# Second-half K projection moved into the first attention half of a transformer layer

## The diff under test

In every block of the first half eight extra matmuls, one in each of its first eight steps, compute one 128 x 512 tile of the second half's K in the PSUM bank that this block doesn't use. DVE casts it to bf16 at the end of the block, and a DMA writes it to a scratch tensor in HBM, because `kf` is still being read. The K weights come in eight slices of 128 columns, one for every four blocks, cast by DVE. After the half, four DMAs of 1 MB load the scratch into `kf`, ahead of the V weights on the same queue; the transposes of the second sweep wait for them. The K call of `p4_sweep` is gone. DMA semaphores can now be reused through a `slot`, and a wait on one takes its latest count.

```diff
+        kstage4 = view(poolD, 20480, F32, [128, 8, 128])
+        wkvh = [view(poolD, 14336, BF16, [128, 8, 128]),
+                view(poolD, 16384, BF16, [128, 8, 128])]
+        kevac2 = [view(poolD, 24576, BF16, [128, 512]),
+                  view(poolD, 25600, BF16, [128, 512])]
...
                 b.wait("tensor", "V", sweep_state["snapV"])
+                if half == 1:
+                    b.wait("tensor", kfload[ktloc // 4], 16)
...
+                    hc, tb2 = kblk[0] // 4, kblk[0] % 4
+                    idle_bk = 4 + (1 - p % 2)
+                    if half == 0 and tb2 == 0:
+                        b.wait("sync", "V", kcast[hc - 1] if hc > 0 else p1_done["V"])
+                        kdd = b.dma(kstage4[:, :, :],
+                                    w_src2[:, :, D + hc * 128: D + (hc + 1) * 128],
+                                    slot="wk")
+                        b.wait("vector", kdd, 16)
+                        b.wait("vector", "T", kwT[hc % 2])
+                        kcast[hc] = b.op("vector", lambda e, o=wkvh[hc % 2][:, :, :],
+                                         s=kstage4[:, :, :]: e.tensor_copy(o, s),
+                                         inc="V")
...
                         emit_eg(idx, fences[idx])
                         if idx + 3 < nk:
                             fences[idx + 3] = emit_qk(idx + 3)
+                        if half == 0 and idx < 8:
+                            b.wait("tensor", "V", kcast[hc])
+                            if idx == 0:
+                                b.wait("tensor", "V", av_free[idle_bk])
+                            b.op("tensor", lambda e, o=bank(idle_bk),
+                                 l=wkvh[hc % 2][:, idx, :],
+                                 r=lnxh[1][:, idx, tb2 * 512:(tb2 + 1) * 512],
+                                 st=(idx == 0), sp=(idx == 7):
+                                 e.matmul(o, l, r, skip_group_check=True, start=st,
+                                          stop=sp), inc="T")
                         emit_av(idx)
                     av_done = b.cnt["T"]
                     b.wait("vector", "T", tfence())
+                    if half == 0:
+                        if ke_dma[kblk[0] % 2]:
+                            b.wait("vector", ke_dma[kblk[0] % 2], 16)
+                        kv = b.op("vector", lambda e, o=kevac2[kblk[0] % 2][:, :],
+                                  s=bank(idle_bk): e.tensor_copy(o, s), inc="V")
+                        av_free[idle_bk] = kv
+                        b.wait("sync", "V", kv)
+                        ke_dma[kblk[0] % 2] = b.dma(
+                            kf2_d[:, hc, tb2 * 512:(tb2 + 1) * 512],
+                            kevac2[kblk[0] % 2][:, :], slot=f"ke{kblk[0] % 2}")
+                        if tb2 == 3:
+                            kwT[hc % 2] = b.cnt["T"]
+                        kblk[0] += 1
...
-        p4_sweep(D, is_v=False)
+        b.wait("sync", ke_dma[0], 16)
+        b.wait("sync", ke_dma[1], 16)
+        for i in range(4):
+            kfload.append(b.dma(kf[:, :, 512 * i:512 * (i + 1)],
+                                kf2_d[:, :, 512 * i:512 * (i + 1)]))
+        b.wait("vector", ke_dma[0], 16)
+        b.wait("vector", ke_dma[1], 16)
         p4_sweep(2 * D, is_v=True)
```

More of the change, by code:

```diff
@@ L66, in op, with _dma_on @@
         return self.cnt[inc]
-    def _dma_on(self, queue, dst, src):
+    def _dma_on(self, queue, dst, src, slot=None):
         key = f"dma{self.dma_n}"
-        assert self.dma_n < self.N_DMA_SEMS, "DMA sem pool exhausted"
-        h = self.dma_sems[self.dma_n]
+        self.dma_n += 1
+        if not hasattr(self, "dma_slots"):
+            self.dma_slots = {}
+        if slot is None:
+            slot = key
+        if slot not in self.dma_slots:
+            assert len(self.dma_slots) < self.N_DMA_SEMS, "DMA sem pool exhausted"
+            self.dma_slots[slot] = [self.dma_sems[len(self.dma_slots)], 0]
+        ent = self.dma_slots[slot]
+        ent[1] += 16
+        h = ent[0]
         self.sem_handles[key] = h
-        self.cnt[key] = 16
-        self.dma_n += 1
+        self.cnt[key] = ent[1]
         for e_ in self.ENGINES:
@@ L79, in _dma_on, with dma, dma2 @@
         return key
[L81 to L85, removed]
+    def dma(self, dst, src, slot=None):
+        return self._dma_on("sync", dst, src, slot)
+    def dma2(self, dst, src, slot=None):
+        return self._dma_on("scalar", dst, src, slot)
     def wait(self, eng, sem, val):
@@ L89, in wait @@
             return
+        if sem.startswith("dma"):
+            val = self.cnt[sem]
         assert val <= self.cnt[sem], f"{eng} waits future {sem}={val} (now {self.cnt[sem]})"
@@ L145, in build_program @@
     y_out = nc.dram_tensor("y", [OWNT, D], F32, kind="ExternalOutput").ap()
+    kf2_d = nc.dram_tensor("kf2scratch", [128, NP, 2048], BF16, kind="Internal").ap()
     dump_specs = {
@@ L661, in kts_of @@
             return list(range(lo, min(8 * c + 8, hi)))
+        kblk = [0]
+        kcast = {}
+        kwT = [0, 0]
+        ke_dma = {0: 0, 1: 0}
+        kfload = []
         def emit_attention(half):
             b.wait("tensor", "V", b.cnt["V"])
+            if half == 0:
+                b.wait("sync", "T", p1_done["T"])
+            else:
+                for k in kfload:
+                    b.wait("tensor", k, 16)
             for c in range(4):
```

## The program it belongs to

```python
x = x + attn(layernorm(x), W_attn, W_proj)     # causal; the weights of a row are polymax, not softmax
x = x + ffn(layernorm(x), U1, V1, b1, U2, V2, b2)   # low rank 256, d_ff 4096, gelu

def polymax(s):          # elementwise, so no row maximum and no row sum
    pos = s * s + 1      # s > 0
    lin = 1 - 0.01 * s   # -100 <= s <= 0
    return (pos if s > 0 else lin) / 1000
```

## Baseline

| what | value |
|---|---|
| median time | 2114.48 us (2113.83 to 2115.12) |
| profiled execution | 2109.3 us |
| span of its slowest core | 2107.8 us |
| PE busy | 1294.1 us (61%) |
| DVE busy | 1257.6 us (60%) |
| ACT busy | 760.6 us (36%) |
| mean granted TensorE clock | 0.726 |

### One profiled run, no edit

The page is one execution under the profiler, slowest core; times in us unless marked ns, Lnnn a source line. Parts: engine busy times, 40 slices in busy tenths (PEclk is TensorE's granted clock), DMA queues, the critical chain, the costliest instruction groups (busy, mean ns, idle before and its releaser), DMA issues.

```text
span 2107.8 us, 22620 instructions; the slowest of 8 cores (2093.5 to 2107.8 us)
## 1 busy us (share of the span) xinstructions
PE 1294.1 (61%) x6880; PEld 467.3 (22%) x6880; DVE 1257.6 (60%) x2171; ACT 760.6 (36%) x1074; POOL 0.2 (0%) x4
## 2 busy tenths in 40 slices
PE   3423285578667777767672927666775461467886
PEld 0001042243222221111110413322221220023332
DVE  4558433244899999999992313489997233344422
ACT  1100000001677777777770000167776000033332
POOL 0000000000000000000000000000000000000000
PEclk8755597799556667777775969855666785579897
DMA  5445201200000000000002020000000443001111
GB/s 164 160 126 193 80 20 60 80 2 1 1 1 1 1 1 1 1 1 1 1 1 80 8 73 1 1 1 1 1 1 21 161 145 113 0 0 41 40 41 40
DMA packets 37398, 87.68 MB, mean 42 GB/s; under 512 B 1953, under 2 KB 7330, under 8 KB 37282
## 3 DMA queue, kind: packets, MB, share of 16 engines
q1 hardware_dynamic: 30562, 75.75, 10.9%
q10 hardware_dynamic: 6720, 10.49, 1.7%
HBM read 77.85 MB, written 8.39 MB: 41 GB/s over the span
## 4 chain that ended last, share of the span: by engine, by line
PE 41%; DVE 28%; issue 16%; DMA 10%; ACT 4%; DVEq 1%; SPq 0%; ACTq 0%
DVE poolD L724 15%; DMA poolD<-W_attn 6%; PE ps L758 5%; PE ps L690 4%; PE ps L1054 3%; PE ps L869 3%; PE ps L614 3%; PE ps L854 3%; PE ps L594 3%; PE ps L960 3%; PE ps L636 3%; PE ps L1074 3%; ACT poolD L711 2%; DVE poolD L737 2%; DMA poolD<-W_proj 1%
## 5 line engine op out<-in xcount | busy, mean ns | idle before, releaser
L711 ACT ACTIVATE poolD<-ps 128x1024 bf16<-128x1024 f32 (+3 forms) x640 | 560.7, 900 | 855.6 <-PE ps L690 674.5
L724 DVE SCALAR_TENSOR_TENSOR poolD<-poolD 128x1024 bf16<-128x1024 bf16 (+3 forms) x640 | 647.8, 1059 | 44.6 <-ACT poolD L711 23.2
L758 PE MATMUL ps<-poolD,poolA 128*64 128x512 bf16 (+3 forms) x1280 | 311.3, 471 | 228.3 <-DVE poolD L724 117.5
L690 PE MATMUL ps<-poolB,poolA 64*128 64x512 bf16 (+3 forms) x1280 | 286.4, 474 | 33.8 <-ACT poolD L716 16.4
L758 PEld LDWEIGHTS ps<-poolD,poolA 128*64 128x64 bf16 x1280 | 94.2, 119 | 420.7 <-issue 420.7
L1066 ACT ACTIVATE poolC<-ps,sb_b1s 128x512 bf16<-128x512 f32 x128 | 87.8, 687 | 115.1 <-PE ps L1054 73.9
L716 ACT ACTIVATE poolD<-ps,consts 128x256 bf16<-128x256 f32 x256 | 124.0, 484 | 0.0
L690 PEld LDWEIGHTS ps<-poolB,poolA 64*128 64x128 bf16 x1280 | 65.1, 102 | 238.6 <-issue 237.5
L766 PE MATMUL ps<-poolD,poolA 128*64 128x128 bf16 x512 | 86.5, 305 | 0.0
L869 PE MATMUL ps<-poolD,poolC 128*128 128x512 bf16 x256 | 63.6, 405 | 36.8 <-DVE poolD L841 36.8
L594 PE MATMUL ps<-poolC,poolD 128*128 128x512 bf16 x256 | 57.9, 391 | 43.5 <-DVE poolD L573 43.5
(11 more groups left out here) (100 smaller groups left out, 1147.0 us busy)
## 6 DMA issues: line engine op xcount, KB each, us to landing
poolD<-x_t SPq DMA_DIRECT2D x8, 2048.0 KB, 9.6
poolA<-x_t SPq DMA_DIRECT2D x8, 2048.0 KB, 9.2
poolD<-W_attn SPq DMA_DIRECT2D x12, 1024.0 KB, 4.9
poolD<-W_attn SPq DMA_DIRECT2D x16, 512.0 KB, 3.6
poolC<-x_own_t SPq DMA_DIRECT2D x8, 1024.0 KB, 5.2
y<-poolC SPq DMA_DIRECT2D x4, 2048.0 KB, 7.0
poolD<-W_proj SPq DMA_DIRECT2D x8, 512.0 KB, 3.7
poolD<-U ACTq DMA_DIRECT2D x5, 512.0 KB, 4.3
```

Of the source, the lines that this page charges most:

```text
L690: e.matmul(o, l, r, skip_group_check=True, start=True, stop=True, tile_position=tp),
L711: e.activation(o, i, AF.Relu), inc="S")
L724: e.scalar_tensor_tensor(o, i, 0.01, i, ALU.add, ALU.mult),
L758: e.matmul(o, l, r, skip_group_check=True, start=st, stop=True, tile_position=tp),
```

## On the chip

The edit saved 0.85% of the run time.

The changed kernel takes 2096.18 us (median) against 2115.12 us: ratio 0.9915, 95% interval 0.989 to 0.9941, about 18 us faster. Ratios here compare only executions in the faster of the two states that this program shows, so they are not quite the quotients of the medians. The profiled execution took 2092.99 us and its slowest core's span is 2091.4 us, 16.4 us less than before.

The account below looks back on a forecast made before the run. VectorE was taken to pace the first attention half, with the K stage after it wholly on the path. Terms: -95.5 + 17 (reload) + 30 (slice waits) + 5 (evictions) + 27 (TensorE) = -16 us, so 2098 us, range 2060 to 2138.

Parts of the forecast that it names:

- The removed stage: After the first attention half: the K stage standing alone, all on the path, is deleted, saving 95.5 us.
- The reload: After the first half: loading K back, 4 MB, queues ahead of the V weights and costs an estimated 17 us.
- The slice waits: In the first half: VectorE waits eight times for a K weight slice and casts it, 3.7 us each, 30 us.
- The evictions: At block seams of the first half: 32 evictions of 0.69 us fit almost wholly into 0.85 us gaps, costing 5 us.
- TensorE: In the first half's loop: K matmuls fit at full clock but delay VectorE up to 0.4 us at half; 27 us.
- a middle between 20 us and 38 us: TensorE's cost in the first half: 38 us with three half-clock steps per block, 20 if full clock returns sooner; counted 27.
- The even spread over the 32 blocks: First half: each of 32 blocks has three half-clock steps, each delaying VectorE by up to 0.4 us, 38 us in all.
- The guess that denser work would bring the full clock back sooner: In first-half blocks: the added matmuls might end the half clock earlier, making TensorE's cost 20 us instead of 38.
- The way to the other side: First half: half clock through all eight steps costs 102 us instead of 27, about 2173 us; slower by over 2%: 0.08.

## Looking back

### Why the prediction was right

The forecast was 2098 us and the kernel took 2096.18. The main cause: the change removes a separate K stage of 95.5 us and gives about 79 us of it back, as VectorE's waits for slices of K weights (33.5 us), as K matmuls that TensorE runs at half clock in the attention loop (29.6 us), and as the reload of K ahead of the V weights (15.4 us). With all three taken away (slices requested early, seven eighths of the K matmuls and the reload left out) the kernel took 2024.88 us, 71 us less than the changed kernel. The terms, one by one, on the slowest core:

- **The removed stage, 95.5 us, all on the path.** It held. The stage is gone from the timeline, and without the three costs the kernel was 89 us faster than before; the remainder is seen as a half still 5.7 us longer, mostly the wait for the first slice, and a first V wait 1.5 us longer.

- **The reload, forecast 17 us for 4 MB queued ahead of the V weights, measured 15.4.** VectorE waits 19.24 us for the first V weights instead of 3.80. The mechanism was right: the wait is the transfer of the bytes. The 17 itself was an estimate without a sum; twice the 9.6 us that 2 MB had taken would be 19. Timeline of SyncE's queue in the changed kernel, start and duration of each issue, and two stretches with length, PEclk, DMA share and GB/s:

```profile
1180.18 0.62 SPq L86 DMA_DIRECT2D poolA<-kf2scratch  x1
1180.84 0.64 SPq L86 DMA_DIRECT2D poolA<-kf2scratch  x1
1181.52 2.01 SPq L86 DMA_DIRECT2D poolA<-kf2scratch  x1
1183.57 5.00 SPq L86 DMA_DIRECT2D poolA<-kf2scratch  x1
1188.68 2.59 SPq L86 DMA_DIRECT2D poolD<-W_attn  x1
```

```profile
1182.00:1196.00 14.00, 0.50 1.00 322
1196.00:1198.00 2.00, 0.50 0.22 87
```

  VectorE was done at 1179.11, the first load was issued at 1180.18, and from 1182 to 1196 the DMA engines were busy all the time. The fourth load landed 13.4 us after its issue, at 1197.0, and the V weights right behind it, so that VectorE cast them at 1198.35. SyncE spent 8.40 us on the four issues, but that is not a second cost: the first two took 0.62 and 0.64 us, and the fourth ended at 1188.57, just as the first load landed (1188.5). The issues waited for the transfers. The Trainium skill says of this, in "DMA: Bandwidth & Descriptors", section "Issuing engines are not separate DMA queues", that issuing from several engines saves only the sequencer's time for initiating a DMA, "which is usually small relative to the DMA itself". The trace agrees: 0.62 us for an issue that nothing held up, beside 16.8 us for the four loads. With the reload left out the wait was still 5.29 us, so 1.5 of the 15.4 us are not the reload's. Issuing the V weights ahead of the reload was not tried.

- **The slice waits, forecast 30 us, measured 33.5.** The mechanism was right, the size a little low: 4.2 us for each of eight instead of 3.7 (the forecast's own parts, 3.80 - 0.9 + 0.69, add up to 3.6). I took the wait of 3.80 us from the old weight load and let the output copies cover 0.9 of it; in fact 4.0 us of wait were left behind those copies (32.2 us over the eight). Requesting each slice but the first three blocks earlier, and nothing else, made the kernel 33 us faster, 2063.4 us; the seven blocks concerned gave 29 us of it. VectorE paces the loop, so what it loses in a wait is not made good later.

- **The evictions, forecast 5 us, measured about nothing.** They sit in the gap that VectorE had at every seam between blocks (0.85 us before, 0.19 after). With seven eighths of the K matmuls left out and all evictions kept, ordinary blocks took 12.10 and 20.83 to 20.89 us, as in the kernel before.

- **TensorE, forecast 27 us, measured 29.6.** The step held: at half clock the loop leaves PE no room, so K matmuls there delay VectorE; at full clock they fit. Leaving out seven of eight matmuls gave back 29 us. Moving all eight to the end of the block, where the clock is full, gave back 27 us with the same work (2067.36 us). And without any edit, the same block of chunk 0 took 13.50 us on a core at half clock and 11.65 us on one at full clock. So it is the clock of those steps that costs, not the matmuls as such.

  The size was in part luck. The forecast took a middle between 20 us and 38 us, three steps at half clock in each of 32 blocks at 0.4 us. On the slowest core 147 of the 256 K matmuls, and not 96, took 0.55 us or more, and each cost 29.6/147 = 0.20 us: a step of PE was 1.65 us against VectorE's 1.14, but VectorE waited only when the scores made ahead were used up. A K matmul at half clock held PE for 0.54 us (847.92 to 848.46) and not 0.43. By the same count on ordinary blocks, the slowest core and one other, at half clock nearly all through chunk 0, lost 29 us, and the other six lost 17 to 26 us. The even spread over the 32 blocks was off too: 1.37 us each in chunk 0, 0.34 us in chunk 3. The guess that denser work would bring the full clock back sooner is not borne out early in the block in chunks 2 and 3: half clock lasted for the first 5.6 to 9.6 us of an ordinary block before, and for 5.1 to 8.7 us after. In chunk 0 it is, on some cores: every ordinary block there ran at 0.50 on every core before, and some now reach 1.00.

- **The way to the other side, 2173 us with half clock through all eight steps of every block,** came true only in chunk 0, where 63 of 64 K matmuls on the slowest core took the time of half clock. Even there a block lost 1.37 us and not 8 x 0.4; that the masking, which gives VectorE more work per step, hides the rest is my reading and was not tested.

The sum of the measured terms, -95.5 + 15.4 + 33.5 + 29.6 = -17.0 us, agrees with the spans (-16.4 us; the stages ahead of the half took 2.3 us more in this execution, those after the first V weights 1.7 us less). That it came so near was helped by errors that cancel: -1.6, +3.5, -5 and +2.6 us.

### What to carry to other kernels

Work moved into the gaps of another engine's loop is free only if it fits at the clock that those steps have: here the same eight matmuls cost 0.3 to 1.4 us per block at its start, and at its end nothing in three chunks of four. A weight slice that an in-order engine waits for must be requested well ahead (here three blocks did), because on the engine that sets the pace every such wait is added in full. And a removed stage should be booked against three bills before it counts as a gain: what the work costs in its new place, how its inputs get there, and how its result gets back.

### What was not expected of the hardware

- TensorE's clock falls to half in the middle of the attention loop. In one block of the changed kernel it was 0.50 (1.2 GHz) at 848 us with PE busy all the time, 1.00 (2.4 GHz) at 854 and 0.50 again at 862, after steps in which PE paused for up to 0.73 us at a time. The Trainium skill, "TensorE: Matmul & The Clock Gate", section "A second HAM failure mode: psum-queue depth-cycling", tells of a kernel whose short pauses between groups of matmuls made the clock swing between half and full rate; the trace agrees: extra matmuls in exactly those steps kept the clock full up to the seam and shortened ordinary blocks to 20.44 us in chunks 2 and 3, against 20.88 and 20.85 us in the kernel before, which had less to do.
- SyncE was held in its issues by loads under way. Of four loads of 1 MB in rows of 1 KB the first two took 0.62 and 0.64 us to issue, the third 2.01 and the fourth 5.00; on each of the eight cores the fourth issue ended within 0.4 us of the landing of the first load. Here the long issues were no cost of their own, since the DMA engines were busy (share 1.00) all the while.
